# Three layers on one core: the attention stage's first hop ahead of the keys' spread, small scalars off VectorE, the low halves of the attention weights one turn later

## Chip, core and metric

One core of a Trainium2 chip. The time is the device time of one execution in microseconds (us), the median of 3 runs. PE is TensorE's matrix unit (PEld its weight loads), DVE is VectorE, ACT ScalarE, POOL GpSimd, SP the engine that issues the transfers.

## What is computed

Four residual layers, each followed by a layer norm over the last axis, over x of shape 32 x 256 x 512. The change touches the first two, which the kernel runs as one stage (`attention_and_hop`); the last two (`kernel_similarity_layers`) stay as they are.

```
# layer 0, graph attention; w_m is the matrix adj
q = einsum('c,bcn->bn', wq, x);  k = einsum('c,bcn->bn', wk, x)
scores = leaky(q[:, None, :] + k[:, :, None], 0.01)
att = softmax(scores);  agg = einsum('bcn,bmn->bcm', x, att)
x = layernorm(x + relu(einsum('oc,bcm->bom', adj, agg) + bm))
# layer 1, one hop over the graph, W = adj * adj
x = layernorm(x + einsum('bnf,nm->bmf', x, W) + bias)
```

## The kernel before

The matrix products keep fp32 accuracy by splitting each operand: the high half is a rounded copy (fp32r), the low half what the rounding left. A product is three passes, high x high, low x high, high x low. Each operand so needs one copy on ACT (names with `_high`) and one subtraction on POOL or DVE (names with `_low`).

Each of the 32 images goes through a pipeline, one turn per image. The order of the work in a turn is written out by hand, for each engine apart (the five functions `turn`), and semaphores join them. Turn n holds pieces of four images:

- Image n+1: `y_chunks` multiplies x by adj with the q and k vectors as two more columns (24 PE instructions in 4 chunks). ACT copies the chunks (`y_high`), DVE takes the low halves (`y_low`) and the largest q of each row (`q_top`). `spread_q` transposes these, DVE's `shifts` reduces them to qmax and shifts q and k by it (kpos, qs), ACT takes three exponentials, `spread_k` spreads the keys' exponential over the partitions (4 transposes into `kbank`). DVE's `e_max` makes the attention weights, a chunk of 128 x 512 at a time, four chunks; ACT's `e_high` and POOL's `e_low` split them. POOL's `split_x` makes the low half of the input of image n+2 (128 x 1024).
- Image n: `attention(n, par, c)` multiplies weights by y, chunk by chunk (12 PE instructions each). Behind the fourth chunk DVE takes the reciprocals of the sums (`denominators`, L523), ACT scales the result (`outputs`, L398, four instructions), PE transposes it (`attention_out`, 8), and DVE adds the input (`first_residual`, 2), which ACT and POOL split (`s0_high`, `s0_low`).
- Image n-1: the moments of its rows (`first_moments`, the last step L559 adds epsilon to the variance), POOL takes the power -1/2 (`first_rstd`, L327), ACT scales the hop matrix by it and rounds it (`hop_high`, 2), DVE takes its low half (`hop_low`, L573, two instructions of 128 x 256 that read `hop` and `hop2`, both in SBUF). `hop(.., 0)` and `hop(.., 1)` are its two products, 6 PE instructions each, into the same PSUM bank; DVE's `hop_out` empties it with the bias.
- Image n-2 and n-3: the second norm (`hop_row_stats`, `second_moments`, POOL's `second_scalars`, ACT's `second_norm`) and the store.

DVE and PE execute strictly in their written order, so an instruction that waits holds all that is written behind it. On DVE `denominators` stands directly behind the two `hop_low`.

## Time and profile before

| | |
|---|---|
| median of 3 runs | 1842.88 us (1842.31 to 1843.52) |
| the profiled execution, its own time | 1857.89 us |
| its span in the profile | 1856.1 us |
| the attention stage in it | 0 to 471 us, of which the turns 2 to 29 take 13.5 us each |
| PE busy from 62.00 to 448.00 us | 382.09 of 386.00 us |
| DVE busy from 62.00 to 448.00 us | 360.55 of 386.00 us |
| ACT, POOL busy there | 286.55 and 329.46 us |

Read busy time here with care. The profile counts an instruction from its issue to its end, and ends of matrix products are modelled, so PE can be shown busy all through a turn and still have a gap between two issues. An instruction of DVE or POOL that waits for access to the memory counts as busy as well. What an engine could give back is read from a timeline of one turn.

### The profile page before, as it was taken

To read this page: it belongs to the slowest core of one execution; us is meant where nothing else is said; L and a number is where in the kernel's file an instruction comes from. 1 tells how busy PE (TensorE), PEld (TensorE's weight loads), DVE (VectorE), ACT (ScalarE), POOL (GpSimd) and SP (SyncE) were. 2 spreads that over 40 slices of the span, in tenths; PEclk is the share of its full clock that TensorE was granted. 3 is DMA by queue.
4 is the path that set the end of the run, shared out by engine and by line. 5 is a ranking of instruction groups with operands and counts; after the bars stand their busy time and mean duration, and the time that the engine had idled before them with its cause. 6 is when DMAs were issued, how large, how long until landed. Compare 5 with 4: busy or idle time off the path is not lost.

```text
span 1856.1 us, 32119 instructions
## 1 busy us (share of the span) xinstructions
PE 1794.6 (97%) x8984; PEld 1497.8 (81%) x8984; DVE 1526.5 (82%) x4498; ACT 913.4 (49%) x1978; POOL 719.1 (39%) x717
## 2 busy tenths in 40 slices
PE   6999999999999999999999999999999999999995
PEld 6999999997678888788888877678878888878773
DVE  5999999997478888888888876588888888888876
ACT  4777777775344444454444434344444444444432
POOL 5888888886123222233222222122222322222321
PEclk8999999999999999999999999999999999999997
DMA  2333323336357767666766766266677666676745
GB/s 94 106 113 113 124 103 123 113 125 192 87 125 157 176 150 169 153 175 157 166 164 159 165 145 168 72 171 159 158 167 175 158 165 166 151 167 156 167 131 137
DMA packets 440865, 270.21 MB, mean 146 GB/s; under 512 B 288368, under 2 KB 362864, under 8 KB 440816
## 3 DMA queue, kind: packets, MB, share of 16 engines
q1 hardware_dynamic: 440816, 269.63, 57.4%
q8 instruction: 22, 0.36, 0.1%
q14 instruction: 27, 0.22, 0.1%
HBM read 168.83 MB, written 100.73 MB: 145 GB/s over the span
## 4 chain that ended last, share of the span: by engine, by line
PE 42%; issue 13%; DVE 8%; DMA 6%; POOL 3%; SPq 2%; ACT 1%; POOLq 0%; DVEq 0%; ACTq 0%
PE l_ring L1507 15%; PE l_ring L1549 9%; PE wide L1586 9%; PE l_ring L1553 7%; DMA half_blocks<-l_turned 2%; DMA norm_rows<-l_rn 2%; POOL l_xT L1075 2%; PE l_ring L1532 1%; DMA l_rows<-norm_rows 1%; DVE l_uT L1226 1%; DVE l_turned L1360 1%; SPq L976 1%; DVE l_t_l L1434 1%; PE l_ring L1628 1%; POOL l_rstd L1063 1%
## 5 line engine op out<-in xcount | busy, mean ns | idle before, releaser
L1507 PE MATMUL l_ring<-l_wvo,l_xT 128*128 128x512 f32 x1536 | 361.2, 391 | 1.4 <-DVE l_v L1226 1.4
L1070 POOL TENSOR_TENSOR l_kT<-l_kT 128x512 fp32r<-128x512 f32 x64 | 82.7, 1293 | 713.7 <-ACT l_kT L1143 713.7
L1507 PEld LDWEIGHTS l_ring<-l_wvo,l_xT 128*128 128x128 f32 x1536 | 289.3, 189 | 63.3 <-DVE l_v L1226 3.1
L1107 ACT ACTIVATE l_uT<-l_ring 128x512 fp32r<-128x512 f32 x256 | 150.5, 595 | 247.1 <-PE l_ring L1553 246.4
L1586 PE MATMUL wide<-l_uT,l_xT 128*128 128x512 f32 x1024 | 237.3, 389 | 0.0
L1586 PEld LDWEIGHTS wide<-l_uT,l_xT 128*128 128x128 f32 x1024 | 192.2, 188 | 40.0
L1226 DVE TENSOR_TENSOR l_uT<-l_ring,l_uT 128x512 fp32r<-128x512 f32 x256 | 167.8, 677 | 57.0 <-ACT l_uT L1107 53.2
L1507 PE MATMUL l_ring<-l_v,l_kT 128*128 128x512 f32 x768 | 189.5, 396 | 18.4 <-issue 12.6
L680 PE MATMUL wide<-a_y,a_e 128*128 128x258 f32 x1536 | 193.8, 285 | 1.5 <-POOL a_e L320 1.5
L680 PEld LDWEIGHTS wide<-a_y,a_e 128*128 128x128 f32 x1536 | 189.3, 191 | 1.8 <-POOL a_e L320 1.7
L1507 PEld LDWEIGHTS l_ring<-l_v,l_kT 128*128 128x128 f32 x768 | 147.1, 192 | 50.4 <-issue 13.0
L1075 POOL TENSOR_TENSOR l_xT<-l_x_tr,l_xT 128x512 fp32r<-128x512 f32 x128 | 163.1, 1296 | 40.7 <-ACT l_xT L1128 40.5
L1549 PE MATMUL l_ring<-l_xT,l_wg 128*128 128x512 f32 x640 | 170.0, 395 | 7.3 <-DVE l_uT L1226 5.8
L1149 ACT ACTIVATE l_s<-l_s,l_nmr,l_rstd 128x512 f32<-128x512 f32 x128 | 97.4, 808 | 158.4 <-POOL l_nmr L1065 158.4
L320 POOL TENSOR_TENSOR a_e<-a_e,a_e 128x512 fp32r<-128x512 f32 x128 | 163.1, 1298 | 12.5 <-ACT a_e L392 12.4
L1549 PE MATMUL l_ring<-l_xT,l_wl 128*128 128x512 f32 x640 | 166.9, 391 | 0.4 <-DVE l_v L1226 0.4
L1549 PEld LDWEIGHTS l_ring<-l_xT,l_wg 128*128 128x128 f32 x640 | 117.8, 188 | 43.1 <-DVE l_uT L1226 19.3
L1063 POOL TENSOR_TENSOR l_rstd<-l_ve,l_expo 128x2 f32<-128x2 f32 x64 | 47.4, 740 | 268.1 <-DVE l_nmean L1312 268.1
L1107 ACT ACTIVATE l_v<-l_ring 128x512 fp32r<-128x512 f32 x128 | 74.9, 586 | 143.7 <-PE l_ring L1507 143.7
L1549 PEld LDWEIGHTS l_ring<-l_xT,l_wl 128*128 128x128 f32 x640 | 119.8, 188 | 26.1 <-DVE l_v L1226 0.8
L1553 PE MATMUL l_ring<-l_xT,l_wg 128*128 128x512 f32 x512 | 137.2, 390 | 0.0
L1553 PE MATMUL l_ring<-l_xT,l_wl 128*128 128x512 f32 x512 | 136.9, 389 | 0.0
(138 smaller groups left out, 3272.7 us busy)
## 6 DMA issues: line engine op xcount, KB each, us to landing
l_x_tr<-out_x SPq DMA_DIRECT2D x128, 256.0 KB, 4.8
half_blocks<-l_turned SPq DMA_DIRECT2D x256, 128.0 KB, 2.8
l_halfT<-half_blocks SPq DMA_DIRECT2D x64, 512.0 KB, 5.1
l_s<-out_x SPq DMA_DIRECT2D x32, 1024.0 KB, 5.7
out_x<-l_s SPq DMA_DIRECT2D x64, 512.0 KB, 6.2
a_x_in<-in_x SPq DMA_DIRECT2D x32, 512.0 KB, 3.3
a_x_res<-in_x SPq DMA_DIRECT2D x32, 512.0 KB, 4.3
out_x<-a_yout SPq DMA_DIRECT2D x32, 512.0 KB, 2.8
```

Source lines behind the costliest of these rows:

```text
L320: nc.gpsimd.tensor_tensor(e2[par][:, LO, c], e[:, c], e2[par][:, HI, c].bitcast(F32), ALU.subtract).then_inc(e_lo, 1)
L680: ins = nc.tensor.matmul(agg[:, i, 0:YW], e2[par][:, l, c, i * P:(i + 1) * P], y2[par][:, r, c, 0:YW], start=(c == 0 and (l, r) == PASSES[0]),
L1063: nc.gpsimd.tensor_tensor(rstd[:, of], ve[:, of], expo[:, of], ALU.pow).then_inc(ln_step, 1)
L1070: nc.gpsimd.tensor_tensor(lo, kT[:, b].rearrange("p q x t -> p x q t"), hi.bitcast(F32), ALU.subtract).then_inc(kT_ready, 1)
L1075: nc.gpsimd.tensor_tensor(xT2[par][:, LO, t], x_tr[:, t], xT2[par][:, HI, t].bitcast(F32), ALU.subtract).then_inc(xT_ready, 1)
L1107: nc.scalar.activation(target(name, par)[HI], ring[:, order.bank(name)], ACT.Copy).then_inc(hi_ready, 1)
L1149: nc.scalar.activation(s[:, i], s[:, i], ACT.Identity, bias=nmr[:, i:i + 1], scale=rstd[:, i:i + 1]).then_inc(y_ready, 1)
L1226: nc.vector.tensor_tensor(lo, ring[:, order.bank(name)], hi.bitcast(F32), ALU.subtract).then_inc(ring_free, 1)
L1507: ins = nc.tensor.matmul(ring[:, bank], lhs(l, k), rhs(r, k), start=(n == 0), stop=(n == 3 * len(ks) - 1))
L1549: nc.tensor.matmul(ring[:, bank], w[:, h, k, of], xT[:, HI, k], start=(k == COLUMNS[j][0] and h == HI), stop=False)
L1553: ins = nc.tensor.matmul(ring[:, bank], whole, xT[:, LO, k], start=False, stop=(k == ND - 1))
L1586: ins = nc.tensor.matmul(gram[:, i], xT2[par][:, HI, k, i * P:(i + 1) * P], uT2[:, r, k, :, b * C:(b + 1) * C], start=(k == LATEST[0] and ...
```

## The change

- PE: `spread_q` stands behind the third attention chunk instead of the second. `hop(n-1, .., 0)` stands directly behind the fourth chunk, ahead of `spread_k`, which is now next to the output's transposes. The hop waits for its operands one half at a time.
- DVE: kpos and qs are no longer made here but on ACT (which gets three small instructions: a Relu with qmax as bias, a negated qmax, an Identity with that as bias). The variance plus epsilon and the negated mean of the second norm go to POOL as two more small `tensor_tensor`. L559 becomes a `tensor_scalar`. `e_max` of the chunks 2 and 3 is made at the start of the next turn, between the pieces of y. Both `hop_row_stats` stand ahead of `shifts`; `hop_low` is directly behind it, `second_moments` behind `denominators`.
- ACT and POOL: the splits of the weights' chunks 1 to 3 follow into the next turn, the second half of s0 as well (behind `first_rstd` on POOL). On POOL `split_x` stands ahead of `second_scalars`. `second_norm` is written in two halves, in two turns.
- Start: separate semaphores for the constants, and the first x split by chunks, half of it on DVE.

```diff
--- before.py
+++ after.py
...
             def second_scalars(m):
 
-                pool.wait_ge(moments_ready, 2 * m + 2)
+                pool.wait_ge(mv_ready[1], NC * m + NC)
                 pool.wait_ge(y_ready, NC * m)
+                nc.gpsimd.tensor_tensor(ve[:, 1], mv[:, 1, :, 1], eps[:], ALU.add).then_inc(ln_step, 1)
+                nc.gpsimd.tensor_tensor(nmean[:], mv[:, 1, :, 0], minus[:], ALU.mult).then_inc(ln_step, 1)
+                pool.wait_ge(ln_step, 4 * m + 1)
                 nc.gpsimd.tensor_tensor(rstd[:, 1], ve[:, 1], nhalf[:], ALU.pow).then_inc(ln_step, 1)
-                pool.wait_ge(ln_step, 2 * m + 1)
+                pool.wait_ge(ln_step, 4 * m + 3)
                 nc.gpsimd.tensor_tensor(nmr[:], nmean[:], rstd[:, 1], ALU.mult).then_inc(ln_step, 1)
 
             def turn(n, par, before, earlier, earliest, coming, later):
-                e_low(n, par, 3)
+                for c in range(1, NN):
+                    e_low(n, par, c)
                 if before:
+                    first_rstd(n - 1)
                     s0_low(n - 1, 1 - par, 1)
-                    first_rstd(n - 1)
+                if later:
+                    split_x(n + 2)
                 if earlier:
                     second_scalars(n - 2)
-                if later:
-                    split_x(n + 2)
                 if coming:
                     e_low(n + 1, 1 - par, 0)
-                    e_low(n + 1, 1 - par, 1)
                 s0_low(n, par, 0)
-                if coming:
-                    e_low(n + 1, 1 - par, 2)
...
             def exponentials(m):
-                act.wait_ge(shifted, 2 * m + 1)
+                act.wait_ge(qmax_ready, m + 1)
+                nc.scalar.activation(kpos[:], qk[:, 1], ACT.Relu, bias=qmax[:]).then_inc(kpos_ready, 1)
+                nc.scalar.activation(nqmax[:], qmax[:], ACT.Copy, scale=-1.0).then_inc(nqmax_ready, 1)
+                act.wait_ge(kpos_ready, m + 1)
                 nc.scalar.activation(kexp[:], kpos[:], ACT.Exp, scale=SLOPE - 1.0).then_inc(exp_ready, 1)
-                act.wait_ge(shifted, 2 * m + 2)
+                act.wait_ge(nqmax_ready, m + 1)
+                nc.scalar.activation(qs[:], qk[:, 0], ACT.Identity, bias=nqmax[:]).then_inc(qs_ready, 1)
+                act.wait_ge(qs_ready, m + 1)
                 nc.scalar.activation(ea[:], qs[:], ACT.Exp).then_inc(exp_ready, 1)
                 nc.scalar.activation(eb[:], qs[:], ACT.Exp, scale=SLOPE).then_inc(exp_ready, 1)
...
             def turn(n, par, before, earlier, earliest, coming, later):
                 if coming:
                     y_high(n + 1, 1 - par, 0)
-                e_high(n, par, 3)
+                e_high(n, par, 1)
                 if coming:
                     y_high(n + 1, 1 - par, 1)
+                e_high(n, par, 2)
+                if coming:
                     y_high(n + 1, 1 - par, 2)
                     y_high(n + 1, 1 - par, 3)
+                e_high(n, par, 3)
                 if earliest:
-                    second_norm(n - 3, 1 - par)
+                    second_norm(n - 3, 1 - par, 1)
+                if before:
+                    s0_high(n - 1, 1 - par, 1, earlier)
                 if later:
                     x_high(n + 2)
                 if before:
@@ -438,24 +456,24 @@
                 outputs(n)
                 if coming:
                     e_high(n + 1, 1 - par, 0)
-                    e_high(n + 1, 1 - par, 1)
                 s0_high(n, par, 0, before)
-                s0_high(n, par, 1, before)
-                if coming:
-                    e_high(n + 1, 1 - par, 2)
-
-            x_high(0)
+                if earlier:
+                    second_norm(n - 2, par, 0)
+
...
+            dve.wait_ge(adjT_loaded, 32)
...
+            dve.wait_ge(x_hi, 1)
+            nc.vector.tensor_tensor(x2[:, LO, 1], x_in[:, 1], x2[:, HI, 1].bitcast(F32), ALU.subtract).then_inc(first_lo, 1)
...
                 dve.wait_ge(q_full, m + 1)
                 nc.vector.tensor_reduce(qmax[:], kbank[:, 0:P], AX.X, ALU.max).then_inc(qmax_ready, 1)
-                dve.wait_ge(qmax_ready, m + 1)
-                nc.vector.scalar_tensor_tensor(out=kpos[:], in0=qk[:, 1], scalar=qmax[:], in1=zeros[:],
-                                               op0=ALU.add, op1=ALU.max).then_inc(shifted, 1)
-                nc.vector.scalar_tensor_tensor(out=qs[:], in0=qk[:, 0], scalar=qmax[:], in1=zeros[:],
-                                               op0=ALU.subtract, op1=ALU.add).then_inc(shifted, 1)
...
             def first_moments(m):
                 dve.wait_ge(rstd_ready, m)
                 moments(0, m)
-                nc.vector.scalar_tensor_tensor(out=ve[:, 0], in0=mv[:, 0, :, 1], scalar=LN_EPS, in1=zeros[:, 0:NC],
-                                               op0=ALU.add, op1=ALU.add).then_inc(ve_ready, 1)
+                dve.wait_ge(mv_ready[0], NC * m + NC)
+                nc.vector.tensor_scalar(ve[:, 0], mv[:, 0, :, 1], LN_EPS, None, ALU.add).then_inc(ve_ready, 1)
 
             def second_moments(m):
-                dve.wait_ge(ln_step, 2 * m)
+                dve.wait_ge(ln_step, 4 * m)
                 moments(1, m)
-                nc.vector.scalar_tensor_tensor(out=ve[:, 1], in0=mv[:, 1, :, 1], scalar=LN_EPS, in1=zeros[:, 0:NC],
-                                               op0=ALU.add, op1=ALU.add).then_inc(moments_ready, 1)
-                nc.vector.scalar_tensor_tensor(out=nmean[:], in0=mv[:, 1, :, 0], scalar=-1.0, in1=zeros[:, 0:NC],
-                                               op0=ALU.mult, op1=ALU.add).then_inc(moments_ready, 1)
...
             def turn(n, par, before, earlier, earliest, coming, later):
+                first = not before
                 if coming:
                     y_low(n + 1, 1 - par, 0)
-                if before:
-                    s0_row_stats(n - 1, 0)
+                e_max(n, 2, first)
                 if coming:
                     y_low(n + 1, 1 - par, 1)
                 if before:
+                    s0_row_stats(n - 1, 0)
+                e_max(n, 3, first)
+                if before:
                     s0_row_stats(n - 1, 1)
+                    first_moments(n - 1)
                 if coming:
                     y_low(n + 1, 1 - par, 2)
                     y_low(n + 1, 1 - par, 3)
                     q_top(n + 1)
-                if before:
-                    first_moments(n - 1)
                 if earlier:
                     hop_row_stats(n - 2, par, 0)
+                    hop_row_stats(n - 2, par, 1)
                 if coming:
                     shifts(n + 1)
-                if earlier:
-                    hop_row_stats(n - 2, par, 1)
-                    second_moments(n - 2)
                 if before:
                     hop_low(n - 1)
                 denominators(n)
+                if earlier:
+                    second_moments(n - 2)
+                if before:
+                    hop_out(n - 1, 1 - par, 0, earliest)
                 if coming:
                     e_max(n + 1, 0)
-                    e_max(n + 1, 1)
-                if before:
-                    hop_out(n - 1, 1 - par, 0, earlier)
                 first_residual(n, 0)
                 first_residual(n, 1)
                 if coming:
-                    e_max(n + 1, 2)
+                    e_max(n + 1, 1)
                 if before:
-                    hop_out(n - 1, 1 - par, 1)
-                if coming:
-                    e_max(n + 1, 3)
+                    hop_out(n - 1, 1 - par, 1, earliest)
...
                         pe.wait_ge(s1_ready, NC * m)
-                    pe.wait_ge(s0_lo, NC * m + NC)
-                    pe.wait_ge(hop_lo, NC * m + NC)
                 elif banks[1] == banks[0]:
                     pe.wait_ge(s1_ready, NC * m + 1)
                 else:
                     pe.wait_ge(s0_ready, NC * m + NC)
                 for k in range(NC):
+                    if i == 0:
+                        pe.wait_ge(s0_lo, NC * m + k + 1)
+                        pe.wait_ge(hop_lo, NC * m + k + 1)
                     for l, r in PASSES:
                         ins = nc.tensor.matmul(ring[:, banks[i]], hop2[:, l, k, i * P:(i + 1) * P], s02[par][:, r, k],
                                                start=(k == 0 and (l, r) == PASSES[0]),
@@ -722,20 +732,21 @@
                     y_chunks(n + 1, before, earlier)
                 attention(n, par, 0)
                 attention(n, par, 1)
+                attention(n, par, 2)
                 if coming:
                     spread_q(n + 1)
-                attention(n, par, 2)
                 attention(n, par, 3)
+                if before:
+                    hop(n - 1, 1 - par, 0, coming)
                 if coming:
                     spread_k(n + 1)
-                if before:
-                    hop(n - 1, 1 - par, 0, coming)
                 attention_out(n, 0, coming)
                 attention_out(n, 1, coming)
```

Two places show what stands where. The first is POOL in the loop of the stage. Before, from the last `e_low` (a_e) of a turn on: the low half of s0 (a_s), the first norm's power (a_rstd), the two instructions of the second norm, then `split_x` (a_x).

```order
L320 TENSOR_TENSOR a_e_0<-a_e,a_e_0 128x512
L330 ISA
L331 TENSOR_TENSOR a_s_1<-a_s,a_s_1 128x512
L327 TENSOR_TENSOR a_rstd<-a_ve,a_nhalf 128x2
L336 ISA
L338 TENSOR_TENSOR a_rstd<-a_ve,a_nhalf 128x2
L339 REGISTER_ALU
L340 TENSOR_TENSOR a_nmr<-a_nmean,a_rstd 128x2
L315 REGISTER_ALU
L316 TENSOR_TENSOR a_x<-a_x_in,a_x 128x1024
```

The same piece of POOL's program now, from the first norm's power on.

```order
L336 TENSOR_TENSOR a_rstd<-a_ve,a_nhalf 128x2
L339 REGISTER_ALU
L340 TENSOR_TENSOR a_s_1<-a_s,a_s_1 128x512
L324 REGISTER_ALU
L325 TENSOR_TENSOR a_x<-a_x_in,a_x 128x1024
L345 ISA
L347 TENSOR_TENSOR a_ve<-a_mv,a_eps 128x2
L348 TENSOR_TENSOR a_nmean<-a_mv,a_minus 128x2
L349 ISA
L350 TENSOR_TENSOR a_rstd<-a_ve,a_nhalf 128x2
L351 REGISTER_ALU
L352 TENSOR_TENSOR a_nmr<-a_nmean,a_rstd 128x2
```

The low half of s0 and `split_x` now stand directly behind the first norm's power, with nothing of the second norm between.

The second place is DVE in turn 3, from the variance plus epsilon (a_ve) of image n-1 to the reciprocal (a_rden). Before:

```order
L559 SCALAR_TENSOR_TENSOR a_ve<-a_mv,a_zeros 128x2
L546 BN_STATS a_stats<-a_s_1 128x6
L503 TENSOR_REDUCE a_qmax<-a_kbank 128x1
L505 SCALAR_TENSOR_TENSOR a_kpos<-a_qk,a_qmax,a_zeros 128x4
L507 SCALAR_TENSOR_TENSOR a_qs<-a_qk,a_qmax,a_zeros 128x4
L546 BN_STATS a_stats<-a_s_1 128x6
L551 MEMSET a_spare 128x1
L553 BN_AGGR a_mv<-a_stats 128x2 x2
L565 SCALAR_TENSOR_TENSOR a_ve<-a_mv,a_zeros 128x2
L567 SCALAR_TENSOR_TENSOR a_nmean<-a_mv,a_zeros 128x2
L573 SCALAR_TENSOR_TENSOR a_hop<-a_hop,a_rstd 128x256 x2
L523 RECIPROCAL a_rden<-wide 128x4
```

Now:

```order
L574 TENSOR_SCALAR a_ve<-a_mv 128x2
L512 TENSOR_TENSOR a_y_0<-a_ring,a_y_0 128x256 x2
L518 TENSOR_REDUCE a_qtop<-a_qk 128x1
L561 BN_STATS a_stats<-a_s_1 128x6 x2
L523 TENSOR_REDUCE a_qmax<-a_kbank 128x1
L583 SCALAR_TENSOR_TENSOR a_hop<-a_hop,a_rstd 128x256 x2
L538 RECIPROCAL a_rden<-wide 128x4
L566 MEMSET a_spare 128x1
L568 BN_AGGR a_mv<-a_stats 128x2 x2
L557 TENSOR_TENSOR a_s_0<-a_ring,a_biasb 128x512
```

Two `y_low` and `q_top` have moved behind the variance, the four small instructions are gone, and the moments of the second norm stand behind the reciprocal. The two `hop_low` (L573 before, L583 now) are still directly ahead of it.

## Rows read from the trace of the kernel before

**Rows 1.** The page, part 1: busy time and share of the span.

```profile
PE 1794.6 (97%) x8984; PEld 1497.8 (81%) x8984; DVE 1526.5 (82%) x4498; ACT 913.4 (49%) x1978; POOL 719.1 (39%) x717
```

**Rows 2.** Waits, 0 to 540 us: total us, times, longest us.

```profile
PEld a_ring L656 <- DVE a_y L492: 5.2, 27, 0.2
```

**Rows 3.** Timeline of one turn, PE: start, us, instruction.

```profile
251.35 3.28 PE L656 MATMUL a_ring<-a_adjq,a_x 128*128 128x258 f32 x24
...
257.38 3.14 PE L680 MATMUL wide<-a_y,a_e 128*128 128x258 f32 x24
...
260.36 0.60 PE L671 MATMUL a_kbank<-ident,a_kexp 128*128 128x128 f32 x4
...
260.77 1.61 PE L715 MATMUL a_ring<-a_s,a_hop 128*128 128x512 f32 x6
...
262.47 1.09 PE L696 MATMUL a_ring<-ident,a_oT 128*128 128x128 f32 x8
...
263.36 1.67 PE L715 MATMUL a_ring<-a_s,a_hop 128*128 128x512 f32 x6
...
264.87 3.27 PE L656 MATMUL a_ring<-a_adjq,a_x 128*128 128x258 f32 x24
```

**Rows 4.** Timeline of the same turn, DVE, POOL and ACT.

```profile
255.24 0.74 DVE L492 TENSOR_TENSOR a_y<-a_ring,a_y 128x256 fp32r<-128x256 f32 x2
...
256.06 1.31 POOL L331 TENSOR_TENSOR a_s<-a_s,a_s 128x512 fp32r<-128x512 f32 x1
256.24 1.15 DVE L559 SCALAR_TENSOR_TENSOR a_ve<-a_mv,a_zeros 128x2 f32<-128x2 f32 x1
...
257.31 0.68 DVE L546 BATCH_NORM_STATS2 a_stats<-a_s 128x6 f32<-128x512 f32 x1
...
257.47 0.69 POOL L327 TENSOR_TENSOR a_rstd<-a_ve,a_nhalf 128x2 f32<-128x2 f32 x1
257.92 0.27 DVE L503 TENSOR_REDUCE a_qmax<-a_kbank 128x1 f32<-128x128 f32 x1
...
259.75 0.88 DVE L573 SCALAR_TENSOR_TENSOR a_hop<-a_hop,a_rstd 128x256 fp32r<-128x256 f32 x2
259.91 0.86 POOL L338 TENSOR_TENSOR a_rstd<-a_ve,a_nhalf 128x2 f32<-128x2 f32 x1 [1.75 <-DVE a_nmean L567]
...
260.56 0.18 DVE L523 RECIPROCAL a_rden<-wide 128x4 f32<-128x4 f32 x1
...
260.77 1.57 ACT L398 ACTIVATE a_oT<-wide,a_rden 128x256 f32<-128x256 f32 x4 [1.39 <-DVE a_rden L523]
260.86 0.20 POOL L340 TENSOR_TENSOR a_nmr<-a_nmean,a_rstd 128x2 f32<-128x2 f32 x1
261.00 2.39 POOL L316 TENSOR_TENSOR a_x<-a_x_in,a_x 128x1024 fp32r<-128x1024 f32 x1
...
265.97 0.80 DVE L517 TENSOR_SCALAR a_e<-a_kbank,a_eb,a_ea 128x512 f32<-128x512 f32 x1
```

**Rows 5.** Timeline behind the last turn, DVE and POOL.

```profile
449.04 0.88 DVE L573 SCALAR_TENSOR_TENSOR a_hop<-a_hop,a_rstd 128x256 fp32r<-128x256 f32 x2 [0.61 <-ACT a_hop L412]
449.27 0.30 POOL L340 TENSOR_TENSOR a_nmr<-a_nmean,a_rstd 128x2 f32<-128x2 f32 x1
```

**Rows 6.** Timeline at the start of the later layers, POOL and DVE.

```profile
474.94 5.12 POOL L1075 TENSOR_TENSOR l_xT<-l_x_tr,l_xT 128x512 fp32r<-128x512 f32 x4 [2.96 <-ACT l_xT L1128]
...
476.40 1.24 DVE L1282 TENSOR_TENSOR l_adj_off<-l_adj_off,l_t_g 128x128 f32<-128x128 f32 x1
```

**Rows 7.** Two stretches: us, busy us of each engine, PE's granted clock (after POOL).

```profile
34.40:37.50 3.10, 3.07 (x14) 3.10 (x15) 2.79 (x5) 2.78 (x8) 3.10 (x4) 0.50 0.41 130
448.30:450.00 1.70, 0.11 (x1) 0.00 (x0) 1.09 (x5) 0.91 (x2) 1.16 (x3) 1.00 0.37 140
```

**Rows 8.** Timeline of the start, DVE.

```profile
7.92 0.98 DVE L473 COPY a_adjq<-a_cols 128x2 f32<-128x2 f32 x2 [6.01 <-DMA a_biasb<-in_bias]
...
16.71 2.12 DVE L505 SCALAR_TENSOR_TENSOR a_kpos<-a_qk,a_qmax,a_zeros 128x4 f32<-128x4 f32 x1
```

71 lines of the change are left out of this document (40 added, 31 removed).

## The prediction, made before the kernel ran

> **What bounds the kernel now.** I read the page's busy times first [rows 1]: PE is shown busy for 97% of the span, DVE for 82%. So anything that takes work off DVE alone gains nothing unless PE was waiting for it. The change touches the attention stage only, so next come the waits of that stage, and then a timeline of one steady turn, since the busy share hides the gaps. PE's rows [rows 3] give a turn of 264.87 - 251.35 = 13.52 us, and two gaps in it. The first: the six products of the first hop start at 260.77. They are issued about 0.23 apart (twelve of them fill 260.77 to 262.1 and 263.36 to 264.7), so the last has gone at 262.13, but the output's transposes start at 262.47. ACT's four scalings of the output end at 260.77 + 1.57 = 262.34 [rows 4]. That is a gap of 0.34. The second: the fourth chunk of y waits for DVE's first `y_low`, 5.2 us in 27 turns, 0.19 each [rows 2]. Everything else in the turn is issue after issue. PE can therefore give back at most 0.34 + 0.19 = 0.53 us of a turn, 15 us in all.
>
> DVE is almost as tight. The reciprocal starts at 260.56, 0.20 behind the end of attention on PE (260.36), which is when its sums are complete, and the second `hop_low` has just released DVE (259.75 + 0.88 = 260.63, with an overlap of some 0.08 between neighbours) [rows 3, 4]. So a DVE that is late at this place by x delays the reciprocal, the four scalings, the transposes and the turn by x.
>
> **A resource that no engine owns.** DVE's addition of epsilon works on 128 x 2 elements, yet it takes 1.15 us, from 256.24 to 257.39, and POOL's subtraction beside it runs from 256.06 to 257.37 [rows 4]. It was held until POOL had finished. The same at the start: kpos, 128 x 4, takes 2.12 us [rows 8]. With larger operands the trace shows it too: while POOL runs four subtractions back to back (5.12 us, 1.27 each), a DVE addition of 128 x 128 takes 1.24 us, the length of one of them [rows 6]. All of these DVE instructions read two tensors in SBUF, as `hop_low` does. The other direction is there as well: POOL's power takes 0.86 us where it meets the two `hop_low` and 0.69 where it doesn't [rows 4]. And POOL gets in between two that stand back to back: its small product starts at 449.27 under the first `hop_low` and ends at 449.57, while the second holds DVE until 449.92 [rows 5]. Had it been kept out until then, it would have ended after 449.9.
>
> In the kernel before, `hop_low` never meets this. On POOL the second norm's power stands ahead of `split_x` and waits for DVE's `second_moments`, which DVE executes directly ahead of `hop_low`. So POOL is idle when `hop_low` begins, and `split_x` starts at 261.00, after it [rows 4].
>
> **The change, part by part.** Count from the moment at which the addition of epsilon is through, E (257.39 before). It stays exposed to POOL, now to the third `e_low`; as a one-input instruction it might pass, which would put DVE earlier and alters nothing below.
>
> POOL from E: the first norm's power, 0.08 + 0.69; the low half of s0, 1.30; `split_x`, 2.39 [rows 4]. It is busy without a gap until E + 4.4, and the border between the last two lies at E + 2.0. `split_x` can't be late: ACT makes its high half ahead of `hop_high`, so it is ready whenever `hop_low` is.
>
> DVE from E: two `y_low` 0.66, `q_top` 0.07, two row statistics 0.61 apart (257.31 to 257.92) 1.22, the reduction to qmax about 0.2; less the overlap of 0.08, `hop_low` is asked for at E + 2.05 and its second at E + 2.45 [rows 4]. If epsilon isn't held, `hop_low` waits for qmax and comes about 0.5 earlier, still inside POOL's 3.7 us.
>
> So at least one of the two meets `split_x`. If the first gets the border, the second waits for `split_x`, which itself starts 0.2 later, and ends at about E + 4.9. If POOL gets it, both come behind: the first ends at about E + 4.65, the second at E + 5.05. With POOL idle the second would end at E + 2.95. DVE is late by 1.95 to 2.1.
>
> How much of that reaches the turn? Count from the first product of y, 0 now. The first chunk is complete and copied at 1.4 (an estimate: six products of 0.12 each and their end at 0.95, ACT's copies 0.43). From there `y_low`, `e_max`, `y_low`, a row statistic and `e_max` again (0.33, 0.72, 0.34, 0.60, 0.80) end at 4.2, ACT's copy, POOL's subtraction (1.30) and the handovers end at 6.25, which is E. With POOL idle DVE would then be free for the reciprocal at 9.1. PE has its sums at 2.95 + 5.9 + 0.2 = 9.05 [rows 3, 4]. So DVE alone would now set this place by some 0.1, and of the 0.19 gained at y 0.1 would be left: a turn of 13.4 us. All of DVE's lateness therefore counts: 1.95 - 0.1 to 2.1 - 0.1, **1.85 to 2.0 us a turn; I take 1.9**, as which of the two gets the border is open. On PE the first hop's second half, the keys' spread and the transposes stand behind `hop_low`, and nothing covers it.
>
> The Trainium skill, SBUF — State Buffer, section Who interferes with whom, says what these rows show: a DVE instruction with two inputs in SBUF and a GpSimd instruction that reads SBUF share a port and exclude each other for a whole instruction, whoever is first. By that rule the two `hop_low` are blocked as computed; were they free to overlap, the sum would be that of the second rival.
>
> Other terms. Moving `hop(.., 0)` ahead of `spread_k` is worth nothing by itself: between attention and transposes PE has both in either order, 1.36 + 0.41 = 1.77 against the 2.10 that reciprocal and scalings need [rows 3, 4]. `y_low` 0 now stands first on DVE and `e_max` 2 behind it, so the gap of 0.19 at y goes: this is in the 1.9 already. Three small ACT instructions more, taken as 0.20 each like POOL's small product [rows 4], lie ahead of the scalings; qmax is ready at E + 2.2, they end at E + 3.3, hidden behind the late `hop_low`, and would cost 0 to 0.2 a turn without it. POOL's two more small ones, 0.20 each, fit in its idle time. SP's load of x waits for `split_x`, which isn't later than it was by more than the turn is longer.
>
> `split_x` is made in the turns up to 29 and `hop_low` from turn 1 on: 29 turns x 1.9 = +55. The last two turns have no `split_x`: 0, between -1 and +2. Start: the constants' copies waited until 7.92 for the bias, the last of four transfers, and kpos was held 1.9 of its 2.12 us by POOL [rows 8]; as PE starts some 0.9 earlier and kpos is on ACT, -2.8, between 0 and -4.
>
> **The clock.** PE will stand idle for 1.6 to 2.1 us in each turn. The clock was granted at 0.50, 1.2 GHz, from 34.40 to 37.50, after PE had waited twice in turn 0, and at 1.00, 2.4 GHz, from 448.30 to 450.00, where PE did 0.11 us of work in 1.70 [rows 7]. Such a fall costs half of its 3.1 us, 1.55. Between none of the 29 turns (0) and all of them (+45) I take one in eight, +6, as the nearest waits in length kept the clock.
>
> **Sum.** 55 + 6 - 2.8 = +58 us. The profiled execution took 1857.89 against the median of 1842.88, so it would be 1916 for an execution like it, and 1901 in the runs' median, +3.2%. Less than 0.2% (3.7 us) would not be told from no change.
>
> **The rivals.**
> First, the slow clock in most turns: for it speaks that idle time in turn 0 was of the same length, against it the second row of [rows 7]. 29 x 1.0 to 1.55 more: 1925 to 1945. Chance 0.12.
> Second, faster: the two `hop_low` pass together at the border, because DVE keeps the access from one to the next. Then the reciprocal waits for PE alone or for DVE by 0.1; a turn gives back 0.1 to 0.19, 28 of them 3 to 5 us, and the start 2.8: 1835 to 1838. It decides if the first `hop_low` is asked for before E + 2.0 and POOL isn't let in at 0.4 later; [rows 5] speak against that. Chance 0.09.
> Third, no difference: as the second, but ACT's longer exponentials delay the scalings by 0.2 a turn: 1843. Chance 0.04.
> Fourth, only part of the price: `hop_low` is held by the low half of s0 and `split_x` comes later than computed, 0.2 to 1.3 a turn: 1846 to 1878. Chance 0.05.
>
> **How the numbers follow.** The forecast has 0.70, with a range of its own of 1878 to 1925: 29 x 1.4 - 4 = +37 below, for a border that falls well for DVE in some turns, 29 x 2.0 + 25 for the clock above. With the first rival it holds 0.82, so the range is 1877 to 1942. Faster 0.09, same 0.04, slower 0.87.
>
> **What would show it.** In the changed kernel's timeline `hop_low` no longer takes 0.48 us each but one of a pair over 2 us, ending with POOL's `split_x`; DVE's wait ahead of the reciprocal is gone, and PE waits some 2 us a turn for `hop_low` and the scalings; a turn takes 15.3 to 15.5 us; the wait of 0.19 at y is gone; kpos on ACT isn't held. Wrong would be: `hop_low` at 0.48 throughout beside a running `split_x`, or a turn of 13.4 us. A clock below 1.00 in the later turns would point to the first rival.

## The result and the profile after

The changed kernel took 1899.78 us (median of 4 runs, 1897.18 to 1901.58), the kernel before 1843.2 us (median of 4, 1842.31 to 1846.33). The ratio is 1.030, with a 95% interval of 1.029 to 1.0314: slower by 57 us. The profiled execution after is one of the four, 1901.58 us with a span of 1899.7.

The page's busy times, part 1, and the last row of part 2 that is PE's granted clock in 40 slices:

```profile
PE 1792.5 (94%) x8984; PEld 1502.2 (79%) x8984; DVE 1575.6 (83%) x4370; ACT 937.5 (49%) x2075; POOL 731.6 (39%) x783
...
PEclk9999999999999999999999999999999999999998
```

PE does as much as before [rows 1] in a longer span. DVE issues 128 instructions fewer, the small ones that moved away, and is yet busy 49 us longer: its instructions last longer. That is what a hold looks like: an instruction that has been issued, waits for access to the memory and counts as busy meanwhile. The waits of the first stage, 0 to 560 us (total us, times, longest us), name the place:

```profile
PEld a_ring L725 <- issue: 62.4, 33, 2.3
ACT a_oT L411 <- DVE a_rden L538: 58.2, 31, 2.3
PE a_ring L725 <- DVE a_hop L583: 53.2, 30, 2.1
```

L583 is `hop_low`, L725 the product of the hop, L538 the reciprocal, L411 the output's scalings. PE waits for `hop_low` and ACT for the reciprocal behind it. The wait of y for `y_low` [rows 2] is gone.

The timeline of one turn, all engines (start, us, instruction), from POOL's third `e_low` on:

```profile
254.52 1.30 POOL L329 TENSOR_TENSOR a_e<-a_e,a_e 128x512 fp32r<-128x512 f32 x1 [0.34 <-ACT a_e L405]
254.79 1.05 DVE L574 TENSOR_SCALAR a_ve<-a_mv 128x2 f32<-128x2 f32 x1
...
256.57 1.30 POOL L340 TENSOR_TENSOR a_s<-a_s,a_s 128x512 fp32r<-128x512 f32 x1
...
257.82 2.37 POOL L325 TENSOR_TENSOR a_x<-a_x_in,a_x 128x1024 fp32r<-128x1024 f32 x1
257.87 3.00 DVE L583 SCALAR_TENSOR_TENSOR a_hop<-a_hop,a_rstd 128x256 fp32r<-128x256 f32 x2
...
260.62 1.62 PE L725 MATMUL a_ring<-a_s,a_hop 128*128 128x512 f32 x6 [2.07 <-DVE a_hop L583]
260.79 0.17 DVE L538 RECIPROCAL a_rden<-wide 128x4 f32<-128x4 f32 x1
...
260.99 1.57 ACT L411 ACTIVATE a_oT<-wide,a_rden 128x256 f32<-128x256 f32 x4 [1.96 <-DVE a_rden L538]
...
262.69 1.09 PE L705 MATMUL a_ring<-ident,a_oT 128*128 128x128 f32 x8
...
265.00 3.10 PE L665 MATMUL a_ring<-a_adjq,a_x 128*128 128x258 f32 x24
```

The two `hop_low` together took 0.88 before [rows 4] and take 3.00 now, and they are asked for 0.05 behind the start of `split_x` (L325). The reciprocal, DVE's next instruction, comes out of it late, and with it the four scalings and the transposes. One turn later the border falls the other way, DVE 0.04 ahead:

```profile
273.28 2.97 DVE L583 SCALAR_TENSOR_TENSOR a_hop<-a_hop,a_rstd 128x256 fp32r<-128x256 f32 x2
273.32 2.65 POOL L325 TENSOR_TENSOR a_x<-a_x_in,a_x 128x1024 fp32r<-128x1024 f32 x1
...
273.90 0.93 PE L725 MATMUL a_ring<-a_s,a_hop 128*128 128x512 f32 x3
...
276.40 0.94 PE L725 MATMUL a_ring<-a_s,a_hop 128*128 128x512 f32 x3 [1.57 <-DVE a_hop L583]
...
280.39 3.06 PE L665 MATMUL a_ring<-a_adjq,a_x 128*128 128x258 f32 x24
```

Now POOL is the one that is held first (2.65 instead of 2.37), gets in between the two `hop_low`, and the second stands behind it. PE can do half of the hop at once, but the reciprocal is late just the same. From turn 3 on the two kinds alternate, and in each of the 29 turns one of the two `hop_low` takes 2.58 to 2.61 us. Counted from one y to the next, the two turns shown take 265.00 - 249.59 = 15.41 and 280.39 - 265.00 = 15.39 us.

The clock fell in three of the 29 turns, which took 16.8 us each. The wait of PE ahead of one such fall, and two windows (us, busy us and count by engine, then the granted clock, DMA share, GB/s):

```profile
291.41 1.62 PE L725 MATMUL a_ring<-a_s,a_hop 128*128 128x512 f32 x6 [2.07 <-DVE a_hop L583]
```

```profile
291.00:292.80 1.80, 1.39 (x6) 1.18 (x7) 0.92 (x6) 1.02 (x3) 0.80 (x3) 1.00 0.30 47
292.80:295.90 3.10, 3.10 (x16) 2.93 (x14) 2.46 (x4) 1.35 (x4) 0.61 (x3) 0.52 0.37 142
```

The granted clock of the second window, 0.52, is the lower of the two levels, 1.2 GHz, for nearly all of it. All three falls are in turns in which POOL is first, where PE's wait for `hop_low` is in one piece, 1.96 to 2.08 us: three of 15 such turns. In the 14 turns in which DVE is first PE waits 1.57 us and then about 0.3, and the clock never fell. The kernel before has one fall in the same stretch, in turn 1 [rows 7], which the changed kernel doesn't have.

The start, PE and ACT: the first three y (L665) and kpos:

```profile
9.25 4.78 PE L665 MATMUL a_ring<-a_adjq,a_x 128*128 128x258 f32 x24 [9.25 <-DVE a_x L495]
...
15.78 0.30 ACT L393 ACTIVATE a_kpos<-a_qk,a_qmax 128x4 f32<-128x4 f32 x1 [0.32 <-DVE a_qmax L523]
18.14 5.38 PE L665 MATMUL a_ring<-a_adjq,a_x 128*128 128x258 f32 x24 [0.67 <-POOL a_x L325]
...
32.85 3.14 PE L665 MATMUL a_ring<-a_adjq,a_x 128*128 128x258 f32 x24 [0.50 <-DVE a_s L546]
```

PE starts 0.9 earlier, kpos isn't held (2.12 before [rows 8]), and the third y starts 1.6 earlier. The stage's end is taken as the first product of the later layers (L1532 before, L1543 after), here in the timeline of PE of before and then of after:

```profile
471.76 8.91 PE L1532 MATMUL l_ring<-l_stage_a 128*128 128x128 f32 x40 [1.10 <-PEq L136]
```

```profile
528.57 6.59 PE L1543 MATMUL l_ring<-l_stage_a 128*128 128x128 f32 x28 [2.76 <-PEq L136]
```

That is 56.8 us later, the whole of the 57. The balance: 1.6 less up to the third y (34.43 to 32.85); turns 1 to 29, from the third y to the last, 450.6 (483.40 - 32.85) instead of 392.9 us (427.34 - 34.43), 57.6 more, in which the three falls are 3 x 1.4 = 4.2; and 0.8 more behind the last y (45.2 against 44.4). The two profiled spans differ by 43.6 only, because the profiled execution of before ran 15 us above its median: behind the stage's end it took 1384.3 us, and the one of after 1371.2.

### The profile page after: what moved, and what is told of

It reads as the page before. It is cut to its first block, busy times and chain, and to the rows that moved or that the text cites. A ratio compares the mean times of both kernels' runs of the same rounds, so it can differ in the third digit from the quotient of the medians.

```text
span 1899.7 us, 32280 instructions
## 1 busy us (share of the span) xinstructions
PE 1792.5 (94%) x8984; PEld 1502.2 (79%) x8984; DVE 1575.6 (83%) x4370; ACT 937.5 (49%) x2075; POOL 731.6 (39%) x783
## 4 chain that ended last, share of the span: by engine, by line
PE 52%; issue 9%; DVE 6%; POOL 2%; DMA 2%; ACT 1%; SPq 0%; POOLq 0%; ACTq 0%; DVEq 0%
PE l_ring L1518 20%; PE l_ring L1560 12%; PE wide L1597 10%; PE l_ring L1564 9%; POOL l_xT L1086 1%; DMA half_blocks<-l_turned 1%; DVE l_turned L1371 1%; POOL l_rstd L1074 1%; DVE l_uT L1237 0%; PE l_ring L1543 0%; DVE l_t_l L1445 0%; DVE l_stats L1312 0%; ACT l_s L1160 0%; DVE l_v L1237 0%; DVE l_s L1310 0%
## 5 line engine op out<-in xcount | busy, mean ns | idle before, releaser
L1560 PE MATMUL l_ring<-l_xT,l_wl 128*128 128x512 f32 x640 | 166.8, 390 | 0.0
L725 PE MATMUL a_ring<-a_s,a_hop 128*128 128x512 f32 x384 | 110.6, 419 | 53.2 <-DVE a_hop L583 53.2
```

The source lines that it names most:

```text
L725: ins = nc.tensor.matmul(ring[:, banks[i]], hop2[:, l, k, i * P:(i + 1) * P], s02[par][:, r, k], start=(k == 0 and (l, r) == PASSES[0]), s ...
L1560: nc.tensor.matmul(ring[:, bank], w[:, h, k, of], xT[:, HI, k], start=(k == COLUMNS[j][0] and h == HI), stop=False)
```

## Experiments

Each kernel differs by what its diff shows; where a later one builds on an earlier one, the text says so. They ran in four groups, each with its own runs of the kernel before (medians 1843.4, 1853.4, 1846.1 and 1860.6 us), so ratios are compared, not times. "Turn" is a mean of 28: the start of the last y less that of the fourth, divided by 28; it is 13.51 before and 15.55 after (15.40 without the three turns in which the clock fell). "Stage end" is the start of the later layers' first product.

| kernel | ratio to before | 95% | turn, us | stage end, us |
|---|---|---|---|---|
| before | 1 | | 13.51 | 471.8 |
| after | 1.0302 | 1.0290 to 1.0314 | 15.55 | 528.6 |
| split_late | 1.0014 | 1.0004 to 1.0025 | 13.44 | 473.6 |
| split_halves | 1.0209 | 1.0191 to 1.0228 | 14.86 | 509.6 |
| hop_low_one_input | 0.9969 | 0.9957 to 0.9981 | 13.34 | 465.4 |
| before_split_early | 1.0259 | 1.0241 to 1.0277 | 15.20 | 518.1 |
| before_per_scaling | 0.9973 | 0.9956 to 0.9990 | 13.40 | 469.0 |
| split_late_per_scaling | 1.0013 | 0.9997 to 1.0029 | 13.46 | 472.8 |
| split_late_keys_first | 1.0043 | 1.0026 to 1.0060 | 13.69 | 479.1 |
| before_new_start | 0.9985 | 0.9970 to 1.0000 | 13.52 | 470.7 |
| residual_first | 1.0087 | 1.0069 to 1.0106 | 13.89 | 486.6 |
| residual_first_eps_pool | 1.0047 | 1.0029 to 1.0065 | 13.84 | 485.5 |
| before_new_start_per_scaling | 0.9959 | 0.9946 to 0.9972 | 13.46 | 469.0 |
| split_late_eps_pool | 0.9987 | 0.9969 to 1.0005 | 13.44 | 470.9 |

**One swap on POOL takes the loss away (split_late).**

```diff
-                if later:
-                    split_x(n + 2)
                 if earlier:
                     second_scalars(n - 2)
+                if later:
+                    split_x(n + 2)
```

> The changed kernel with one swap: POOL's split_x (the low half of x two images ahead) stands behind the second norm's scalars again, which wait for DVE's second moments and so for hop_low to be through. Theory (a): DVE's hop_low and POOL's split_x exclude each other for whole instructions, and that is all of the loss. Then hop_low takes about 0.48 us each, PE's wait of 2.1 us for it goes, a turn takes 13.4 to 13.6 us instead of 15.4, and the time is 1899.8 - 29 x 1.8 to 2.0 = 1842 to 1848. Theory (b): the loss comes from the new order on PE and on ACT (first hop ahead of the keys' spread, more small ACT work), and the collision only fills time that would be lost anyway: at most a few us come back, 1890 to 1900.

Measured: 1845.08 us, ratio 1.0014. A turn of it, POOL and DVE:

```profile
271.95 0.86 DVE L583 SCALAR_TENSOR_TENSOR a_hop<-a_hop,a_rstd 128x256 fp32r<-128x256 f32 x2
272.74 0.17 DVE L538 RECIPROCAL a_rden<-wide 128x4 f32<-128x4 f32 x1
...
274.41 2.38 POOL L325 TENSOR_TENSOR a_x<-a_x_in,a_x 128x1024 fp32r<-128x1024 f32 x1
```

Both `hop_low` pass in 0.86, and `split_x` stands behind them. Order of PE, work on ACT and everything else are those of the changed kernel, so 53 us (1.0302 - 1.0014, of 1843) of the 57 hang on where `split_x` stands. Theory (b) is out. Two losses are left in the trace: turn 1 (15.20 us), where no second norm exists yet and `split_x` isn't kept behind anything, and 4 us in the last turns, where DVE's residual waits 2.8 us:

```profile
439.76 1.41 DVE L546 SCALAR_TENSOR_TENSOR a_s<-a_ring,a_nbm,a_x_res 128x512 f32<-128x512 f32 x2 [2.79 <-issue]
```

The row doesn't name the releaser. The residual's x is loaded by SP's queue, in which it stands behind the first loads of the later layers, so it is likely that load; this wasn't tried. In hop_low_one_input below the wait isn't there, and the last turns cost nothing.

**The same swap alone in the kernel before (before_split_early).**

```diff
-                if earlier:
-                    second_scalars(n - 2)
                 if later:
                     split_x(n + 2)
+                if earlier:
+                    second_scalars(n - 2)
```

> The kernel before with one swap alone: on POOL split_x stands ahead of the second norm's power and product instead of behind them. Theory (a): split_x then starts at once behind the first norm's power, 258.2 in the turn shown, and ends at 260.6; of DVE the two small instructions of the second moments that read zeros beside them and both hop_low are asked for from 259.3 on, are held until 260.6 and end some 1.2 us later than before. 29 x 1.0 to 1.4 = 29 to 41 us more: 1872 to 1884. Theory (b), the order on PE and ACT is what costs: this kernel has the old order there, so 1843, no change.

Measured: 1891.76 us, +2.6%, with the old order on every other engine. So the position of `split_x` is enough by itself for most of the loss. It cost more than I expected (48 instead of 29 to 41 us), and not where I expected it:

```profile
268.65 2.40 POOL L316 TENSOR_TENSOR a_x<-a_x_in,a_x 128x1024 fp32r<-128x1024 f32 x1
...
268.93 2.13 DVE L505 SCALAR_TENSOR_TENSOR a_kpos<-a_qk,a_qmax,a_zeros 128x4 f32<-128x4 f32 x1
...
272.37 0.87 DVE L573 SCALAR_TENSOR_TENSOR a_hop<-a_hop,a_rstd 128x256 fp32r<-128x256 f32 x2
```

`hop_low` runs free, at 0.87 for the two. The one that is caught is kpos, which reads zeros as a second tensor, the first such instruction on DVE after `split_x` starts. A row statistic and the second moments, 1.4 us of work, stand behind it in DVE's order and so come after the hold instead of beside `split_x`. The changed kernel has kpos on ACT, so there the first one that can be caught is `hop_low`.

**Which property is held (hop_low_one_input).**

```diff
-                                                   in1=hop2[:, HI, c].bitcast(F32), op0=ALU.mult,
+                                                   in1=kbank[:, 0:C], op0=ALU.mult,
```

> The changed kernel with hop_low's second tensor read from PSUM (256 columns of the keys' bank) instead of from SBUF. It leaves out the subtraction of the true high half, so the low halves of the first hop are wrong; instructions, shapes and waits are the same. Theory (a): only DVE instructions with two inputs in SBUF are held by POOL, so hop_low takes 0.45 to 0.6 us beside a running split_x, and a turn 13.4 to 13.6 us, 1842 to 1850. Theory (b), the order costs it: no change, 1895 to 1900. Theory (c), bandwidth of SBUF: hop_low reads half as much and gets only part back, 1860 to 1885. The addition of epsilon reads one tensor and is still held in the changed kernel, which speaks against (a) in this form: were every DVE instruction held, this run stays at 1900 too, with hop_low at 2.6 to 3 us.

Measured: 1838.71 us, ratio 0.9969, a turn of 13.34 us, all a little below the forecast of (a). As the kernel leaves out the subtraction of the true high half, it is a probe and not a version to use. In the timeline, and in the list of all its 64 `hop_low` (shortest/median/longest ns):

```profile
269.30 0.85 DVE L583 SCALAR_TENSOR_TENSOR a_hop<-a_hop,a_rstd,a_kbank 128x256 fp32r<-128x256 f32 x2
269.33 2.40 POOL L325 TENSOR_TENSOR a_x<-a_x_in,a_x 128x1024 fp32r<-128x1024 f32 x1
```

```profile
L583 DVE SCALAR_TENSOR_TENSOR a_hop<-a_hop,a_rstd,a_kbank x64: 461/467/481, 42.3 to 450.9; 128x256 fp32r<-128x256 f32 x64
```

`split_x` starts 0.03 behind the first `hop_low` and runs on beside both; in half of the turns it is 0.04 ahead. None of the 64 takes over 481 ns. Order, shapes and waits are those of the changed kernel, only the second tensor's memory differs. So the loss is made by `hop_low` having both of its tensors in SBUF while POOL's subtraction runs. A share of bandwidth (c) is out: half of the reads gave back all of the time.

Yet the addition of epsilon reads one tensor and is held (1.05 us above, beside POOL's 1.30). All 32 of the changed kernel, and all 128 of `e_max`, a `tensor_scalar` too, but with its source in PSUM:

```profile
L574 DVE TENSOR_SCALAR a_ve<-a_mv x32: 170/1047/1345, 38.2 to 511.7; 128x2 f32<-128x2 f32 x32
L532 DVE TENSOR_SCALAR a_e<-a_kbank,a_eb,a_ea x128: 793/802/811, 17.5 to 499.2; 128x512 f32<-128x512 f32 x128
```

The addition of epsilon takes 0.17 the one time that POOL is idle; the 31 other times it ends within 0.03 us of POOL's instruction, mostly after 1.05. `hop_low` with its one SBUF tensor wasn't held, `tensor_scalar` from SBUF to SBUF is: "two inputs" isn't the whole of the property. The Trainium skill, VectorE: DVE Perf Modes, section Mode 2×_2P, has the missing half: a one-source instruction such as `tensor_scalar`, with source and result in SBUF and an even outermost count, reads the two halves of its tensor through both read ports. One of the two is the port that DVE shares with GpSimd: the Trainium skill, SBUF — State Buffer, section Who interferes with whom, says that an instruction in this mode contends with GpSimd too. These rows agree. The addition of epsilon, 128 x 2 within SBUF, meets those conditions and is held; `e_max`, whose source in PSUM doesn't meet them, takes 0.79 to 0.81 us each time, though more than half of its 128 run beside an instruction of POOL. The two also differ in size; the same addition with its source in PSUM wasn't tried.

**What is locked is one instruction, and the two engines take turns (split_halves).**

```diff
-                nc.gpsimd.tensor_tensor(x2[:, LO], x_in[:], x2[:, HI].bitcast(F32), ALU.subtract).then_inc(x_lo, 1)
+                for k in range(NC):
+                    ins = nc.gpsimd.tensor_tensor(x2[:, LO, k], x_in[:, k], x2[:, HI, k].bitcast(F32), ALU.subtract)
+                ins.then_inc(x_lo, 1)
```

> The changed kernel with split_x as two POOL instructions of 128 x 512 instead of one of 128 x 1024; place and bytes are the same. Theory (a), exclusion for a whole instruction: what counts is where the borders fall. Where the first hop_low gets the border ahead of split_x, the second is held for 1.3 us instead of 2.4, 0.7 to 1.1 us less a turn; where POOL is first, the two hop_low come in between the halves or one of them behind the second, from 0.7 less to 0.4 more a turn. So the time moves by 10 us or more, most likely down, to 1870 to 1885, and a single hop_low never takes longer than 1.3 + 0.5 us. Theory (c), shared bandwidth: hop_low runs slowly beside POOL all along, the split in two changes nothing, 1898 to 1902.

Measured: 1881.82 us. The turns alternate, 15.36 and 14.31 us. A short turn and the long one behind it (`hop_low` is L585 here, `split_x` L326):

```profile
265.33 1.89 DVE L585 SCALAR_TENSOR_TENSOR a_hop<-a_hop,a_rstd 128x256 fp32r<-128x256 f32 x2
...
279.64 2.94 DVE L585 SCALAR_TENSOR_TENSOR a_hop<-a_hop,a_rstd 128x256 fp32r<-128x256 f32 x2
```

```profile
265.38 2.98 POOL L326 TENSOR_TENSOR a_x<-a_x_in,a_x 128x512 fp32r<-128x512 f32 x2
...
279.60 2.70 POOL L326 TENSOR_TENSOR a_x<-a_x_in,a_x 128x512 fp32r<-128x512 f32 x2
```

At 265.33 DVE is first: `hop_low`, half of x, `hop_low`, half of x; the second `hop_low` is held for one half, and the pair takes 1.89. At 279.60 POOL is first: half, `hop_low`, half, `hop_low`; both are held, one half each, 2.94. The longest single `hop_low` is 1.53 us, within the 1.8 of theory (a), and the time is within its range. So each engine that waits at the border gets in before the other's next instruction, and who is 0.04 to 0.05 us ahead decides over 1.05 us of the turn.

**Is anything else of the change worth something? (split_late_keys_first, before_new_start)** hop_low_one_input above has the rest of the change without the hold of `hop_low`: 0.3% faster than before (0.9957 to 0.9981), 13.34 us a turn instead of 13.51. So the rest isn't worthless, as far as this probe stands for it. split_late gives up that gain in turn 1, at the end and in its turns, which take 0.1 us more (13.44); what makes them longer isn't shown. Two parts were tried alone. The first is PE's order, changed in split_late:

```diff
-                if before:
-                    hop(n - 1, 1 - par, 0, coming)
                 if coming:
                     spread_k(n + 1)
+                if before:
+                    hop(n - 1, 1 - par, 0, coming)
```

> split_late with PE's old order, the keys' spread ahead of the first hop's first half. The prediction held that this move is worth nothing by itself, as PE has both between attention and transposes either way. Then the ratio to split_late is 1.000 +- 0.002, about 1845. Rival: hop_out on DVE, which waits for the hop and stands ahead of e_max, comes 0.4 us later and with it both residuals and y: up to 0.4 x 28 = 11 us more, 1856.

Measured: ratio 1.0043 against 1.0014 of split_late (in different groups, intervals 1.0026 to 1.0060 and 1.0004 to 1.0025), the turn 13.69 against 13.44, the stage's end 5.5 us later. The rival of the expectation holds: with DVE's new order the old PE order costs 0.25 us a turn. The waits of it, 60 to 440 us, and those of split_late for the same instructions:

```profile
DVE a_s L557 <- PE a_ring L725: 42.2, 28, 1.7
PEld a_ring L705 <- issue: 12.7, 26, 0.5
PEld a_ring L665 <- DVE a_s L546: 9.9, 26, 0.5
PEld a_ring L665 <- DVE a_s L557: 4.5, 15, 0.4
```

```profile
DVE a_s L557 <- PE a_ring L725: 32.8, 28, 1.3
PEld a_ring L705 <- issue: 8.3, 26, 0.3
PEld a_ring L665 <- DVE a_s L546: 4.5, 16, 0.3
```

DVE's `hop_out` (L557) waits 0.34 us a turn longer for its product, and the residuals (L546) behind it keep y (L665) waiting.

The start alone, in the kernel before (its main part; the constants' waits are split to match):

```diff
-            split_x(0)
+            pool.wait_ge(first_hi, 1)
+            nc.gpsimd.tensor_tensor(x2[:, LO, 0], x_in[:, 0], x2[:, HI, 0].bitcast(F32), ALU.subtract).then_inc(x_lo, 1)
...
+            dve.wait_ge(x_hi, 1)
+            nc.vector.tensor_tensor(x2[:, LO, 1], x_in[:, 1], x2[:, HI, 1].bitcast(F32), ALU.subtract).then_inc(first_lo, 1)
```

> The kernel before with the new start alone: one semaphore for each group of constants, the first x split by chunks and half of its low part made on DVE. PE's first product comes 0.9 us earlier, at 9.25 instead of 10.16, and kpos stays on DVE and is held by POOL as before. 0.9 to 1.5 us less at the end of the stage, 1841.5 to 1843, which the median can hardly tell; if the clock doesn't fall in turn 1 (32.85 to 35.99 at full speed in the changed kernel, 34.43 to 39.05 at half in the kernel before) 1.5 us more are saved.

Measured: ratio 0.9985 (0.9970 to 1.0000), the stage ends 1.1 us earlier. That agrees with 0.9 to 1.5 but can't be told from nothing by the median.

**PE's gap ahead of the transposes (before_per_scaling, split_late_per_scaling).**

```diff
-                    pe.wait_ge(oT_ready, NN * m + NN)
...
                 for i in range(NN):
+                    if c == 0:
+                        pe.wait_ge(oT_ready, NN * m + i + 1)
                     ins = nc.tensor.transpose(ring[:, OUT_BANK[c], i * P:(i + 1) * P], oT[:, i, c * P:(c + 1) * P],
```

> The kernel before with one edit on PE: the output's transposes wait for ACT's scalings one by one instead of for all four. If PE's gap of 0.34 us ahead of the transposes is what the turn has to give (the first scaling is through long before, at 261.2 against 262.13), a turn takes 13.2 instead of 13.5 us, 28 to 31 x 0.3 = 8 to 10 us less: 1833 to 1836. Rival: DVE's chain from the transposes through the whole turn to the reciprocal is already without a gap, so PE's lead is lost at the next reciprocal or at y: 1839 to 1843.

> The changed kernel with split_x behind the second norm's scalars (as in split_late) and the transposes waiting for the scalings one by one. split_late's turn takes 13.48 us with a wait of 0.31 ahead of the transposes and, in some turns, one of 0.3 at y for DVE's residual. With both gone 13.1 us a turn: 28 x 0.35 = 10 us less than split_late, 1834 to 1837. Rival: the residual's wait at y grows by what the transposes gain, since DVE's second residual ends there, and 0 to 4 us come back: 1841 to 1845.

Measured: 0.9973 (0.9956 to 0.9990) and 1.0013 (0.9997 to 1.0029). In the first the turn goes from 13.51 to 13.40, a third of the gap; in the second nothing comes back. The waits, 60 to 440 us, of the first (L716 is the hop's product, L542 `hop_out`), then of the second:

```profile
PEld a_ring L716 <- DVE a_s L542: 8.6, 28, 0.4
```

```profile
PEld a_ring L665 <- DVE a_s L546: 15.3, 26, 0.6
```

The gap of 0.3 is gone from the transposes and stands at the next thing that PE needs of DVE: the hop's second half, which shares its bank with the first and waits for `hop_out`, or y, which waits for the residual. Of the two gains forecast, 8 to 10 us each, 5 us (0.27%, 2 to 8) are there in the first kernel and none in the second; the rival was the better part of the truth in both.

**Three tries to make room on DVE (residual_first, residual_first_eps_pool, split_late_eps_pool).** The first swaps, in split_late_per_scaling:

```diff
-                if coming:
-                    e_max(n + 1, 0)
                 first_residual(n, 0)
+                if coming:
+                    e_max(n + 1, 0)
                 first_residual(n, 1)
```

The other two move the addition of epsilon to POOL, with and without that swap:

```diff
-                nc.vector.tensor_scalar(ve[:, 0], mv[:, 0, :, 1], LN_EPS, None, ALU.add).then_inc(ve_ready, 1)
...
+                pool.wait_ge(mv_ready[0], NC * m + NC)
+                nc.gpsimd.tensor_tensor(ve[:, 0], mv[:, 0, :, 1], eps[:], ALU.add).then_inc(ve_ready, 1)
```

> split_late_per_scaling with one more swap, on DVE: the first residual of image n ahead of e_max 0 of image n+1 instead of behind it. In split_late_per_scaling y waits 0.6 us a turn for that residual, which stands behind e_max (0.72) and hop_out. With the swap the residual ends some 0.4 to 0.7 earlier (then it waits for the transposes themselves), y's wait goes and a turn takes 13.05 to 13.2 us instead of 13.48: 28 x 0.3 to 0.4 = 8 to 11 us less than split_late, a ratio to before of 0.995 to 0.997. Rival: DVE as a whole has no room left (it is late again at the keys or at e_max, and attention waits for e_low): the turn stays at 13.4 to 13.5, ratio 1.000 to 1.002.

> As residual_first, and the addition of epsilon to the first variance is made by POOL, 0.2 us, instead of by DVE, where it is held by POOL's subtraction for most of its 1.05 us. DVE gets 0.95 us a turn of time back ahead of y_low 2. If DVE bounds the turn of residual_first this gives 0.1 to 0.4 us a turn, 3 to 11 us; if PE does, nothing (within 0.2%). The first norm's power comes 0.3 us later, and with it both high halves and hop_low, which may eat it.

> split_late_per_scaling with the addition of epsilon on POOL instead of DVE; the order of residuals and e_max stays as in the changed kernel. In the new order DVE has no gap from hop_out (behind the first hop) to hop_low: its rows follow each other for 11.06 us, then PE's first half of the hop and its hand-over take 2.4, together 13.46, which is the turn. Of the 11.06 the addition of epsilon takes 1.05, of which some 0.85 is the hold by POOL. Theory (d), this ring sets the turn: with 0.85 out of it, less what DVE then waits for qmax (which PE's keys' transpose allows some 0.3 us earlier than now), a turn takes 13.1 to 13.3 us, 28 x 0.2 to 0.35 = 6 to 10 us less than split_late_per_scaling, a ratio to before of 0.996 to 0.998. Rival: the turn is set elsewhere, 1.001.

Measured: 1.0087, 1.0047 and 0.9987 (0.9969 to 1.0005). The swap makes the turn 0.4 us longer, 13.89, which neither side of its expectation allowed. The residual now waits for the transposes with `e_max` behind it:

```profile
268.68 0.75 DVE L546 SCALAR_TENSOR_TENSOR a_s<-a_ring,a_nbm,a_x_res 128x512 f32<-128x512 f32 x1 [0.35 <-PE a_ring L706]
269.35 0.81 DVE L532 TENSOR_SCALAR a_e<-a_kbank,a_eb,a_ea 128x512 f32<-128x512 f32 x1
```

Moving epsilon then brings the ratio down by 0.004, but the turn by only 0.05 us; the rest isn't explained by the stage. Without the swap it takes a full microsecond off DVE and leaves the turn at 13.44, against 13.46 without it and the 13.1 to 13.3 of theory (d); the interval of its ratio overlaps that of split_late_per_scaling. What became of it (POOL, then DVE):

```profile
270.41 1.29 POOL L342 TENSOR_TENSOR a_s<-a_s,a_s 128x512 fp32r<-128x512 f32 x1
```

```profile
270.81 0.29 DVE L525 TENSOR_REDUCE a_qmax<-a_kbank 128x1 f32<-128x128 f32 x1 [0.44 <-PE a_kbank L674]
271.02 1.36 DVE L583 SCALAR_TENSOR_TENSOR a_hop<-a_hop,a_rstd 128x256 fp32r<-128x256 f32 x2
```

0.44 goes to waiting for the transpose by PE that qmax needs, and then `hop_low` comes before POOL's low half of s0 is through (271.70) and is held by it, 1.36 instead of 0.86. Together that is 0.94 of the 1.05 us. DVE comes earlier and is held by the instruction of POOL that stands one place ahead.

**A version that beats both (before_new_start_per_scaling)**: the kernel before with the new start and the per-scaling wait.

> The kernel before with the new start and with the transposes waiting for the scalings one by one: the gains of before_per_scaling (0.9973) and before_new_start (0.9985) lie in different places, one in every turn, one ahead of the first, so they should add up: a ratio of 0.994 to 0.997. Rival: with the earlier start the images fall differently on the loads and the first turns, and only one of the two is left, 0.997 to 0.999.

Measured: 1839.85 against 1846.14 us of before in the same runs, ratio 0.9959 (0.9946 to 0.9972). That is 0.4% faster than the kernel before; against the changed kernel it is 3.3% (0.9959 / 1.0302), each measured against before. The stage ends at 469.0, as with the per-scaling wait alone, so that the two gains add up isn't shown: its interval overlaps that of before_per_scaling.

## Why the prediction was right, step by step

**The mechanism: shown.** The prediction said that `hop_low` would meet `split_x` and be held for a whole instruction, whoever is first, and that POOL would get in between the two. The pair is held in the turns of both kinds; taking `split_x` away (split_late), or `hop_low`'s second SBUF tensor (hop_low_one_input), brings 13.44 and 13.34 us a turn, where 13.4 was forecast for a turn without the collision; putting `split_x` there alone in the old kernel costs 2.6%. Of the second rival, both `hop_low` passing together, there is no trace: where DVE was first, POOL still got the border behind the first one. By the rule of the Trainium skill that the prediction named (SBUF — State Buffer, section Who interferes with whom) the second in line is blocked fully; the pair's 3.00 and 2.97 us beside a `split_x` of 2.37 agree.

**The terms.** From the end of the addition of epsilon (254.79 + 1.05 = 255.84) the second `hop_low` ends at 260.87, 5.03 later; 5.05 was forecast for POOL first. In the turn with DVE first it is 5.0 (276.25 less 271.25), where 4.9 was forecast. The turn is 15.40, inside 15.3 to 15.5, and 15.40 - 13.51 = 1.89 is the 1.9 of the sum: 54.8 over 29 turns against 55. The whole loss over these turns is 57.6. What is left, 2.8, fits the clock: three falls that cost 4.2, less the one of turn 1 that the kernel before had and the changed one hasn't, some 1.5 by the prediction's own measure. The prediction had +6 and didn't count that one. The term was a choice between 0 and 45, and that it is small is no merit of an argument. All three falls stand at PE's longest waits (1.96 to 2.08 us), and there was none beyond turn 1 where these were 1.57 us or, in before_split_early, 1.38; why they came in three of 15 such turns stays open. The last turns cost 0.8 against 0 (-1 to +2). ACT's small instructions took 0.30 and 0.28 where they read a bias, not 0.20, and the chain ended at 259.03, 3.2 behind epsilon's end, covered as forecast. The y wait of 0.19 is gone.

**Four steps missed.** The clock is the first: 2.8 instead of 6, as above.

The start was put at -2.8 and gave -1.6 at the third y; alone in the old kernel it moved the stage's end by 1.1. The removed hold of kpos was counted in full, but the second y waits for its own `split_x` instead (0.67, at 18.14) and starts 1.7 earlier, not 2.8.

The epsilon addition, "as a one-input instruction it might pass", did not pass. The prediction's property, two tensors in SBUF, was right for `hop_low` and incomplete for `tensor_scalar`. It was left out of the sum, so it cost nothing there.

That moving the hop ahead of the keys' spread is worth nothing by itself was reasoned from PE alone. split_late_keys_first shows 0.25 us a turn, since DVE's `hop_out` now stands in front of `e_max` and waits for the hop. In the sum this was hidden, because both orders were put at 13.4.

The total came out within 2 us (1901 against 1899.78) partly because start (+1.2 off) and end (+0.8) offset the clock (-3.2); the turns' own term was off by 0.2. The ends of the range are a little off as added up: 29 x 1.4 - 4 is 36.6, which gives 1880 and not 1878, and the first rival's own times end at 1945, the range at 1942. At 1899.78 neither matters.
